# Moving a softmax reciprocal, splitting the tile tables and reordering tile loads in a two-layer adaLN kernel

## The chip, the cores and the metric

The program runs on one core of a Trainium2 chip. The core has five engines with their own instruction streams: TensorE (PE, with its weight loads shown as PEld), VectorE (DVE), ScalarE (ACT), GpSimd (POOL) and SyncE (SP). They meet only through semaphores, and each takes its instructions strictly in program order. SP, ACT and POOL also issue the DMA transfers. The metric is the time of one execution in microseconds (us), lower is better; the median of several runs is compared.

## The reference

Two adaLN layers over 8 batches of 256 tokens of width 256. Layer 0 is causal attention with 32 heads, then a gated feed-forward net with a Hadamard transform. Layer 1, which the change is about, is this (cut):

```python
k_lin = (q @ Wk + bk).reshape(*lead, HKV, DH)            # HKV = 1, DH = 128, 16 query heads share it
v_lin = (q @ Wv + bv).reshape(*lead, HKV, DH)
scores = jnp.einsum('...jd,...id->...ji', qx, kx) / DH   # qx, kx, vx from v_lin, k_lin, v_lin
attn = jax.nn.softmax(scores, axis=-1)
out = jnp.einsum('...jk,...kd->...jd', attn, vx)
out = out.reshape(*lead, HQ * DH) @ Wo + bo
...
scores = jax.nn.softmax(x @ gate_w.T, axis=-1)           # 16 experts, 6 taken per token
topk_w, topk_ids = lax.top_k(scores, TOP_K)
combine = jnp.einsum('tk,tke->te', topk_w / topk_w.sum(-1, keepdims=True), one_hot(topk_ids))
out = sum over e of combine[:, e] * swiglu(x, w13[e], w2[e]) + swiglu(x, sw13, sw2)   # routed + shared
```

## The kernel before

**Stages.** Layer 0 runs in eight turns, one per batch (`turn0` of each engine). Layer 1's attention and routing of earlier batches are threaded into these turns as `chain` steps, at places written out by hand. A final part (tables `FIN_*`) does the last layer 0 feed-forward, and the steps of batches 5 and 6. Then comes the feed-forward of layer 1, a loop over steps q = -2 ... 144 that every engine runs in its own program order: q < 32 are the 16 shared tiles of 128 tokens in two halves each (NSH = 32), q >= 32 are 112 routed tiles of 128 rows, each for one expert (NT = 112). The last steps of batches 6 and 7 (B6, B7) are threaded into the shared part by the tables `SH_PE`, `SH_DVE`, `SH_ACT`.

**One step.** In step q TensorE transposes the rows of the tile two steps ahead (L2041), multiplies gate and up for q+1 (L1982), transposes hid of q (L2013) and multiplies down for q-1 (L1982). VectorE makes the low half of the rows two steps ahead (x_low, L1532, every second step in the shared part), the products of q+1 (L1343, L1346 or L1350), the low half of hid (L1358, L1360), then what `SH_DVE` lists for q, then the low half of one expert weight half (`low_half`, L1368). ScalarE does tanh, the high halves, the copy of the tile's result (L1003), the entries of `SH_ACT` and the high half of a weight half (`high_half`, L1014). The weights of 32 halves are converted in place from the raw values of a DMA: 22 of them (`late_at`) at q = 6 ... 27, the last ten (halves 0 to 9, two raw areas RAW[0] and RAW[1], both loaded at q = 33) at q = 36 ... 45 by `LAST_AT`. RAW[1] lies over the token rows (`HR`) that GpSimd sends to the experts, so its load waits until all sends have landed (`sent`).

**Routing tables.** At q = 17 VectorE does `place` of batch 7, which releases GpSimd's last twelve sends (L687), and then `tables` (14 instructions; the last sets `tab_ready`) and `onehot` (three instructions of 128 x 1792), 17 instructions without a pause, then `low_half`; its next x_low is in step 18. The gate and up product of step 19 on TensorE (for tile half 20) waits for that x_low.

**SP's queue.** After the last shared row load SP loads routed tiles (`load_tile`: reads the table entry, waits, issues; four slots, so tile i >= 4 waits for tile i-4 to be transposed and for its weights, `weighted`, to be read). Tiles 0 to 3 alternate with the stores of shared results 13, 14, 15 (L621), each of which waits for its result (`y1_done`). Then eight loads of gate rows, 128 KB each (L624), then tile 4 and the rest.

**Layer 1 softmax.** ScalarE takes exp with row sums (L861), VectorE the reciprocal (L1476) and two multiplies of 128 x 256 (L1478); TensorE's transposition (`probsT`, L1711) waits for these (`p1_norm`). At the output projection VectorE adds the bias out of PSUM (L1482, one 128 x 512 instruction).

## Time and profile before

| | us |
|---|---|
| median of 3 runs | 1130.54 |
| lowest, highest run | 1122.22, 1133.53 |
| profiled execution, its own time | 1124.66 |
| its span, first to last instruction | 1122.9 |
| PE, DVE, ACT, POOL busy in it | 942.5, 710.4, 460.0, 455.9 |

The profiled execution is read by lines (groups of instructions), windows (busy time of each engine in a stretch), the timeline (instructions in order of time, with the idle time before one and what ended it in brackets) and the waits. TensorE's mean granted clock over the span is 0.881 of full.

### The profile page before, as it was taken

Reading aid. Unit: us, or ns where it says so; the run is one execution under the profiler, and the core shown is the slowest. Engines: PE = TensorE matmul, PEld = TensorE weight load, DVE = VectorE, ACT = ScalarE, POOL = GpSimd, SP = SyncE. Lnnn points to the kernel's source line nnn. Section 1 sums busy time; section 2 is a strip of 40 time slices with the busy share of each in tenths; the row PEclk is TensorE's granted clock in tenths of the full one; section 3 lists DMA queues with packets and bytes.
Section 4 is the critical chain, followed back from the end, with each engine's and each line's share of the span. In section 5 each row is a group of like instructions: output and inputs, shape, how many; then the busy total and the mean of one; then the engine's idle time right before and its main releaser. Section 6 shows DMA issues by size and latency. Waiting matters only on the chain. (4 is left out here: it accounts for less than half of the span.)

```text
span 1122.9 us, 21170 instructions
## 1 busy us (share of the span) xinstructions
PE 942.5 (84%) x6577; PEld 749.7 (67%) x6577; DVE 710.4 (63%) x2200; ACT 460.0 (41%) x1120; POOL 455.9 (41%) x479
## 2 busy tenths in 40 slices
PE   1579969899899889889889988686969999999960
PEld 0435746658658657657657668586968999999950
DVE  0671645746736756757748745488838777777747
ACT  0314324263343352353352434254527555555530
POOL 0133014150351561451352444453217676666750
PEclk9866979989869789789789898698979999999985
DMA  9981752705500010100100101652266777777768
GB/s 365 315 262 47 228 165 86 259 12 188 174 23 17 35 52 6 53 32 11 48 33 16 43 32 59 223 208 90 91 195 124 128 125 128 126 129 127 127 102 263
DMA packets 73049, 133.33 MB, mean 119 GB/s; under 512 B 8144, under 2 KB 63312, under 8 KB 71520
## 3 DMA queue, kind: packets, MB, share of 16 engines
q0 software_dynamic: 20736, 28.85, 14.8%
q1 hardware_dynamic: 42528, 50.69, 14.5%
q10 hardware_dynamic: 9680, 52.45, 13.8%
q8 instruction: 59, 0.97, 0.4%
q14 instruction: 46, 0.38, 0.1%
HBM read 96.27 MB, written 77.64 MB: 155 GB/s over the span
## 5 line engine op out<-in xcount | busy, mean ns | idle before, releaser
L761 POOL DMA_INDIRECT ffn_sums<-tile_y,tile_index x112 | 176.4, 1575 | 116.6 <-ACT tile_y L1003 52.0
L1982 PE MATMUL psum<-moe_weights,hT_ffn_high 128*128 (+1 forms) x576 | 135.8, 359 | 14.6 <-DVE hT_ffn_low L1532 14.6
L1237 DVE TENSOR_REDUCE minus_max<-psum 128x2 f32<-128x512 f32 (+1 forms) x192 | 119.1, 683 | 36.1 <-PE psum L1834 28.8
L658 POOL TENSOR_TENSOR hid_low<-hid,hid_high 128x256 fp32r<-128x256 f32 x64 | 46.8, 731 | 197.8 <-ACT hid_high L814 197.8
L687 POOL DMA_INDIRECT expert_rows<-token_rows,places x96 | 99.4, 1036 | 49.8 <-DVE places L1420 25.5
L717 POOL TENSOR_SCALAR_AFFINE_SELECT probs<-probs 128x512 f32<-128x512 f32 x128 | 82.0, 654 | 91.9 <-ACT probs L944 68.6
L1982 PEld LDWEIGHTS psum<-moe_weights,hT_ffn_high 128*128 128x128 f32 x576 | 94.6, 197 | 20.6 <-issue 11.8
L1982 PE MATMUL psum<-moe_weights,hid_high 88*128 (+1 forms) x576 | 106.2, 307 | 0.0
L944 ACT ACTIVATE probs<-psum 128x1024 f32<-128x1024 f32 x64 | 65.6, 1025 | 80.0 <-PE psum L1902 79.9
L1311 DVE COPY ctx_raw<-psum 128x256 f32<-128x256 f32 x64 | 27.1, 423 | 110.5 <-PE psum L1889 110.2
L980 ACT ACTIVATE hid<-psum 128x176 f32<-128x176 f32 x144 | 45.8, 318 | 93.4 <-PE psum L1982 93.1
L1982 PEld LDWEIGHTS psum<-moe_weights,hid_high 88*128 88x128 f32 x576 | 79.8, 196 | 0.6 <-issue 0.5
L1902 PE MATMUL psum<-q_stack,k_stack 26*128 26x512 f32 x128 | 55.5, 518 | 29.0 <-DVE minus_max L1237 14.5
L1532 DVE TENSOR_TENSOR hT_ffn_low<-psum,hT_ffn_high 128x256 fp32r<-128x256 f32 x128 | 54.2, 423 | 39.6 <-ACT hT_ffn_high L1011 39.4
L1343 DVE SCALAR_TENSOR_TENSOR hid<-hid,psum 128x176 f32<-128x176 f32 x144 | 48.3, 335 | 46.9 <-ACT hid L980 46.5
L1982 PE MATMUL psum<-moe_weights,hT_ffn_low 128*128 (+1 forms) x288 | 71.5, 330 | 0.0
L1587 PE MATMUL psum<-hT_ffn_high,w_high 128*128 128x256 f32 x256 | 62.1, 328 | 5.0 <-ACT hT_ffn_high L801 2.7
L2041 PE MATMUL psum<-ident,tile_rows 128*128 128x128 f32 x256 | 52.9, 289 | 14.5 <-DMA tile_rows<-expert_rows 9.2
L988 ACT ACTIVATE hid_high<-psum 88x256 fp32r<-88x256 f32 x144 | 54.8, 381 | 12.3 <-PE psum L2013 11.8
L1003 ACT ACTIVATE tile_y<-psum 128x256 f32<-128x256 f32 x112 | 43.1, 385 | 38.0 <-PE psum L1982 38.0
L1982 PE MATMUL psum<-moe_weights,hid_low 88*128 (+1 forms) x288 | 58.6, 286 | 0.0
L1011 ACT ACTIVATE hT_ffn_high<-psum 128x256 fp32r<-128x256 f32 x128 | 48.7, 381 | 23.6 <-PE psum L2041 13.4
(264 smaller groups left out, 2263.9 us busy)
## 6 DMA issues: line engine op xcount, KB each, us to landing
expert_rows<-in_padrows ACTq DMA_DIRECT2D x8, 4608.0 KB, 24.8
tile_rows<-expert_rows SPq DMA_DIRECT2D x112, 144.0 KB
acc_rows<-ffn_sums SPq DMA_DIRECT2D x24, 256.0 KB, 6.3
ffn_sums<-in_padrows ACTq DMA_DIRECT2D x2, 2048.0 KB, 36.1
moe_raw<-in_moe ACTq DMA_DIRECT2D x3, 1216.0 KB, 11.9
moe_raw<-in_moe ACTq DMA_DIRECT2D x2, 1824.0 KB, 14.0
setup_area<-in_wmod SPq DMA_DIRECT2D x2, 1536.0 KB, 12.8
moe_raw<-in_moe ACTq DMA_DIRECT2D x1, 2432.0 KB, 26.0
```

The source lines that it names most:

```text
L687: po.indirect_dma_start(xs[:, :], bass.IndirectOffsetOnAxis(ap=IDX[par][:, tt, k:k + 1], axis=0), HR[:, par, tt, :], None).then_inc(sent[p ...
L717: po.affine_select(out=pr, in_=pr, compare_op=ALU.is_ge, fill=0.0, base=0, pattern=[[0, REP], [1, P]], channel_multiplier=-1).then_inc(s[" ...
L761: po.indirect_dma_start(acc[i % SUMS][:, :], bass.IndirectOffsetOnAxis(ap=IX[:, i:i + 1], axis=0), YS[:, i % 4, :], None, compute_op=ALU.a ...
L944: nc.scalar.activation(PR[g % 2][:, 0:4 * T], SPA, ACT.Exp, scale=SC0).then_inc(s["exp_done"], 1)
L988: nc.scalar.activation(HH[q % 3][0:HK, :], BK[h_bank(q)][0:HK, 0:T], ACT.Copy, scale=0.5 if q < NSH else 1.0).then_inc(s["high"], 1)
L1011: nc.scalar.activation(HFH[:, u % 2, :], BK[a_bank(u)][:, 0:D], ACT.Copy).then_inc(s["x_high"], 1)
L1237: dve.tensor_reduce(to, B_MAX[gg].rearrange("p (r t) -> p r t", r=REP if u == 0 else 2), AX.X, ALU.max, negate=True).then_inc(s["max_done" ...
L1532: dve.tensor_tensor(HFL[:, u % 2, :], BK[a_bank(u)][:, 0:D], HFH[:, u % 2, :].bitcast(F32), ALU.subtract)\
L1587: ins = mm(out, w[wi], m[mi], start=first, stop=last)
L1902: ins = mm(SPA[:, i * 512:(i + 1) * 512], KST[R, c, 0:P], QST[R, c, 2 * i:2 * i + 2, :], start=True, stop=True)
L1982: ins = mm(out, x(k, xs_), w(k, ws), start=(first and n == 0), stop=(last and n == 5), skip_group_check=True)
L2041: ins = nc.tensor.transpose(BK[a_bank(u)][:, k * P:(k + 1) * P], XT[:, u % 4, k * P:(k + 1) * P], ident)
```

## The change

It has four parts. (1) VectorE no longer multiplies the probabilities by the reciprocal; `probsT` waits for exp (`exp1`), and the bias add becomes two instructions that take the PSUM result times the reciprocal plus the bias. (2) The tables come in five pieces: five instructions at q = 17, nine at q = 18 (`tables2`), and the three one-hot instructions at q = 19, 21 and 23. (3) SP issues tiles 0 to 3 first, then the three shared stores, then tile 4 on; the eight gate row loads come one each behind tiles 24, 32, ... 80. (4) RAW[1] is loaded at q = 22, where ScalarE now waits for all sends, and only RAW[0] at q = 33; the ten conversions are at q = 28 to 33 and 39 to 42 instead of 36 to 45.

```diff
-                  11: [("norm2", B7)], ... 17: [("place", B7), ("tables", B7)]}
+                  11: [("norm2", B7)], ... 17: [("place", B7), ("tables", B7)], 18: [("tables2", B7)],
+                  19: [("from_start", B7)], 21: [("past_end", B7)], 23: [("onehot", B7)]}
-        LAST_AT = list(range(4, 4 + LATE_AT))
+        LAST_AT = [-4, -3, -2, -1, 0, 1, 7, 8, 9, 10]
...
             for i in range(4):
                 load_tile(i)
-                if i < 3:
-                    y = NTT - 3 + i
-                    sp.wait_ge(s["y1_done"], y + 1)
-                    sp.dma_start(acc[0][y * P:(y + 1) * P, :], YB[y % 2][:, :]).then_inc(sh_stored[y % 2], 16)
-            sp.wait_ge(s["onehot"], 1)
-            for b in range(NB):
-                sp.dma_start(GBALL[:, b, :], spread(gate_rows[1, b:b + 1, 1, :], 0, P)).then_inc(gates_stored, 16)
+            for y in range(NTT - 3, NTT):
+                sp.wait_ge(s["y1_done"], y + 1)
+                sp.dma_start(acc[0][y * P:(y + 1) * P, :], YB[y % 2][:, :]).then_inc(sh_stored[y % 2], 16)
             for i in range(4, NT):
                 load_tile(i)
+                if i % 8 == 0 and i // 8 - 3 in range(NB):
+                    b = i // 8 - 3
+                    if b == 0:
+                        sp.wait_ge(s["onehot"], 1)
+                    sp.dma_start(GBALL[:, b, :], ...).then_inc(gates_stored, 16)
...
+                if q == NSH - 10:
+                    for par in range(2):
+                        act.wait_ge(sent[par], 16 * TT * TOPK * (NB // 2))
+                        act.wait_ge(kept[par], 16 * (NB // 2))
+                    act.dma_start(RAW[1][:, :, 1, :], moe[:, SHH:LATE_AT, :]).then_inc(ld_last, 16)
                 if q == NSH + 1:
                     act.wait_ge(s["low"], G0 + NSH)
                     act.wait_ge(s["down_used"], G0 + NSH)
-                    (the two waits above, then loads of RAW[1] and RAW[0])
+                    act.dma_start(RAW[0][:, :, 1, :], moe[:, 0:SHH, :]).then_inc(ld_last, 16)
                 if q - NSH in LAST_AT:
-                    act.wait_ge(ld_last, 32)
-                    high_half(LATE_AT - 1 - LAST_AT.index(q - NSH))
+                    n = LATE_AT - 1 - LAST_AT.index(q - NSH)
+                    act.wait_ge(ld_last, 16 if n >= SHH else 32)
+                    high_half(n)
...
                 if what == "softmax":
                     wait(dve, s["exp1"], b, TT, TT)
                     order(dve, dve.reciprocal(RDN1, DEN1))
-                    for tt in range(TT):
-                        ins = dve.tensor_scalar(x1(b)[:, tt, :], x1(b)[:, tt, :], RDN1[:, tt:tt + 1], None, ALU.mult)
-                    ins.then_inc(s["p1_norm"], 1)
                 if what == "wo":
                     wait(dve, s["wo1_ps"], b, 1, 1)
-                    dve.tensor_tensor(x1(b)[:, :, :], bank1("wo", b)..., spread(BO1...), ALU.add)
+                    for tt in range(TT):
+                        ins = dve.scalar_tensor_tensor(x1(b)[:, tt, :], bank1("wo", b)[:, tt * D:(tt + 1) * D],
+                                                       RDN1[:, tt:tt + 1], BO1[:, :], ALU.mult, ALU.add)
...
                 if what == "probsT":
-                    wait(pe, s["p1_norm"], b, 1, 1)
+                    wait(pe, s["exp1"], b, TT, TT)
```

## Rows read from the trace of the kernel before

**Rows 1.** The page's first line: the span.
```profile
span 1122.9 us, 21170 instructions
```

**Rows 2.** Windows: start:end and length, each engine's busy us, granted clock, DMA share, GB/s.
```profile
811.87:868.10 56.23, 45.78 (x273) 42.16 (x273) 33.43 (x129) 27.57 (x77) 22.53 (x13) 0.85 0.62 157
868.10:1077.26 209.16, 209.05 (x1505) 198.74 (x1505) 155.06 (x660) 119.38 (x376) 145.51 (x95) 1.00 0.76 126
779.29:787.25 7.96, 0.01 (x1) 0.04 (x1) 7.62 (x14) 0.98 (x2) 6.44 (x6) 0.62 0.32 108
787.25:791.13 3.88, 3.88 (x17) 3.76 (x17) 2.78 (x8) 1.30 (x3) 2.98 (x3) 0.50 0.32 114
795.11:799.32 4.21, 4.21 (x32) 3.96 (x31) 3.84 (x11) 3.15 (x9) 0.00 (x0) 1.00 0.30 101
832.00:844.00 12.00, 10.65 (x51) 10.08 (x50) 4.57 (x21) 4.07 (x12) 3.68 (x3) 0.57 1.03 342
```

**Rows 3.** Timeline of PE: start, us, line; idle before and its releaser in brackets.
```profile
811.87 0.43 PE L2041 MATMUL psum<-ident,tile_rows 128*128 128x128 f32 x2
...
818.59 0.64 PE L2041 MATMUL psum<-ident,tile_rows 128*128 128x128 f32 x2 [2.29 <-DMA tile_rows<-expert_rows]
826.18 0.69 PE L2041 MATMUL psum<-ident,tile_rows 128*128 128x128 f32 x2 [3.69 <-DMA tile_rows<-expert_rows]
...
845.76 0.38 PE L2041 MATMUL psum<-ident,tile_rows 128*128 128x128 f32 x2
...
868.10 0.41 PE L2041 MATMUL psum<-ident,tile_rows 128*128 128x128 f32 x2
```

**Rows 4.** Timeline of SP's queue: its stores, tile loads and gate row loads.
```profile
807.60 0.36 SPq L614 DMA_DIRECT2D tile_rows<-expert_rows  x1
...
815.72 0.35 SPq L614 DMA_DIRECT2D tile_rows<-expert_rows  x1
...
824.00 0.35 SPq L614 DMA_DIRECT2D tile_rows<-expert_rows  x1
824.39 3.75 SPq L624 DMA_DIRECT2D gate_rows_all<-gate_rows  x8
828.96 5.32 SPq L614 DMA_DIRECT2D tile_rows<-expert_rows  x5
```

**Rows 5.** Timeline of DVE at q = 17: tables, one-hot, the weight half.
```profile
776.91 0.42 DVE L1432 TENSOR_TENSOR tile_y<-psum,route_tables 128x256 f32<-128x256 f32 x1
...
778.95 0.23 DVE L1438 TENSOR_SCALAR tile_ends<-tile_ends,route_tables 128x16 f32<-128x16 f32 x1
...
780.73 2.02 DVE L1453 TENSOR_TENSOR tile_onehot<-route_tables,tile_ends 128x1792 bf16<-128x1792 f32 x1
...
785.96 0.80 DVE L1368 TENSOR_TENSOR moe_weights<-moe_raw,moe_weights 128x608 fp32r<-128x608 f32 x1
```

**Rows 6.** Timeline of POOL: the longest and the last of batch 7's twelve sends.
```profile
781.07 2.50 POOL L687 DMA_INDIRECT expert_rows<-token_rows,places  x1 [0.30 <-issue]
...
794.01 0.96 POOL L687 DMA_INDIRECT expert_rows<-token_rows,places  x1 [0.30 <-issue]
```

**Rows 7.** DMA in the window 796.5 to 800: all packets, and those of SP and ACT (q1).
```profile
DMA packets 279, 0.26 MB, mean 75 GB/s; under 512 B 30, under 2 KB 278, under 8 KB 278
...
q1 hardware_dynamic: 278, 0.25, 23.4%
```

**Rows 8.** L1478: count, duration in ns (min/median/max), span of starts, shapes.
```profile
L1478 DVE TENSOR_SCALAR xn<-xn,softmax x12: 339/629/3465, 250.1 to 656.0; 128x256 f32<-128x256 f32 x12
```

**Rows 9.** L1711 on PE: idle before it, us and times, until:
```profile
  DVE xn L1478: 3.4, 3
```

**Rows 10.** Lines of DVE by form: the bias add, and a PSUM operation with a per-row factor.
```profile
L1350 DVE SCALAR_TENSOR_TENSOR hid<-hid,route_tables,psum 128x176 f32<-128x176 f32 x112 | 44.6, 398 | 4.0
L1482 DVE TENSOR_TENSOR xn<-psum,bo 128x512 f32<-128x512 f32 x6 | 4.1, 681 | 0.0
```

**Rows 11.** Timeline of PE: the wait behind batch 7's bias add and normalisation.
```profile
757.37 1.09 PE L1574 MATMUL psum<-ident,xn 128*128 128x128 f32 x4 [2.78 <-DVE xn L1099]
```

More of the change, by code:

```diff
@@ L428, in adaln_two_layers @@
             "xT_ps", "x_high", "x_low", "weighted", "tab_ready", "onehot",
-            "kv1_ps", "kv1_done", "v1T_ps", "v1_done", "s1_ps", "nmb1", "exp1", "p1_norm", "pT1_ps", "pT1_done",
+            "kv1_ps", "kv1_done", "v1T_ps", "v1_done", "s1_ps", "nmb1", "exp1", "pT1_ps", "pT1_done",
             "o1_ps", "o1_done", "wo1_ps", "wo1_read",
@@ L482, in adaln_two_layers @@
                   4: [("max", B7), ("route2", B6)], 5: [("softmax", B7)], 6: [("place", B6)], 10: [("wo", B7), ("wo_add", B7), ("mean2", B7)],
-                  11: [("norm2", B7)], 13: [("max2", B7)], 14: [("route", B7)], 15: [("route2", B7)], 17: [("place", B7), ("tables", B7)]}
+                  11: [("norm2", B7)], 13: [("max2", B7)], 14: [("route", B7)], 15: [("route2", B7)], 17: [("place", B7), ("tables", B7)], 18: [("tables2", B7)],
+                  19: [("from_start", B7)], 21: [("past_end", B7)], 23: [("onehot", B7)]}
         SH_ACT = {-1: [("modulate2", B6)], 0: [("modulate", B7)], 1: [("exp2", B6)], 2: [("kv", B7)], 3: [("row", B6)], 4: [("v", B7)],
@@ L1051, in _ @@
                     act.wait_ge(s["down_used"], G0 + NSH)
-                    for par in range(2):
-                        act.wait_ge(sent[par], 16 * TT * TOPK * (NB // 2))
-                        act.wait_ge(kept[par], 16 * (NB // 2))
-                    for n in (1, 0):
-                        lo, hi = RAWS[n]
-                        act.dma_start(RAW[n][:, :, 1, :], moe[:, lo:hi, :]).then_inc(ld_last, 16)
+                    act.dma_start(RAW[0][:, :, 1, :], moe[:, 0:SHH, :]).then_inc(ld_last, 16)
                 if q - NSH in LAST_AT:
-                    act.wait_ge(ld_last, 32)
-                    high_half(LATE_AT - 1 - LAST_AT.index(q - NSH))
+                    n = LATE_AT - 1 - LAST_AT.index(q - NSH)
+                    act.wait_ge(ld_last, 16 if n >= SHH else 32)
+                    high_half(n)
         @block.vector
@@ L1429, in tables @@
                 lt = RFL[:, F_LT - off:F_LT - off + EXP * EXP].rearrange("p (e f) -> p e f", e=EXP)
-                col = RFL[:, F_COL - off:F_COL - off + 1]
                 tiles, ends, starts, done = (TE[:, i, :] for i in range(4))
@@ L1437, in tables, with tables2 @@
                 st(dve, dve.tensor_tensor(starts, ends, tiles, ALU.subtract))
+            def tables2(st):
+                off = F_ROW
+                col = RFL[:, F_COL - off:F_COL - off + 1]
+                tiles, ends, starts, done = (TE[:, i, :] for i in range(4))
                 st(dve, dve.tensor_scalar(done, ends, col, None, ALU.is_le))
@@ L1446, in tables, with onehot @@
                 dve.tensor_scalar(TAB[:, 1:2], TS[:, 3:4], float(EXP - 1), None, ALU.add).then_inc(s["tab_ready"], 1)
-            def onehot(st):
+            def onehot(st, n):
                 at = spread(RFL[:, 0:NT].rearrange("p (i a) -> p i a", a=1), 2, EXP)
                 ends, starts = (spread(TE[:, i:i + 1, :], 1, NT) for i in (1, 2))
-                st(dve, dve.tensor_tensor(OH[:, :, :], at, starts, ALU.is_ge))
-                st(dve, dve.tensor_tensor(OHT, at, ends, ALU.is_ge))
-                dve.tensor_tensor(OH[:, :, :], OH[:, :, :], OHT, ALU.subtract).then_inc(s["onehot"], 1)
-                dve.wait_ge(s["onehot"], 1)
+                if n == 0:
+                    st(dve, dve.tensor_tensor(OH[:, :, :], at, starts, ALU.is_ge))
+                if n == 1:
+                    st(dve, dve.tensor_tensor(OHT, at, ends, ALU.is_ge))
+                if n == 2:
+                    dve.tensor_tensor(OH[:, :, :], OH[:, :, :], OHT, ALU.subtract).then_inc(s["onehot"], 1)
+                    dve.wait_ge(s["onehot"], 1)
             def chain(what, b):
@@ L1476, in chain @@
                     order(dve, dve.reciprocal(RDN1, DEN1))
-                    for tt in range(TT):
-                        ins = dve.tensor_scalar(x1(b)[:, tt, :], x1(b)[:, tt, :], RDN1[:, tt:tt + 1], None, ALU.mult)
-                    ins.then_inc(s["p1_norm"], 1)
                 if what == "wo":
                     wait(dve, s["wo1_ps"], b, 1, 1)
-                    dve.tensor_tensor(x1(b)[:, :, :], bank1("wo", b).rearrange("p (t d) -> p t d", t=TT),
-                                      spread(BO1[:, :].rearrange("p (a d) -> p a d", a=1), 1, TT), ALU.add)\
-                        .then_inc(s["wo1_read"], 1)
+                    for tt in range(TT):
+                        ins = dve.scalar_tensor_tensor(x1(b)[:, tt, :], bank1("wo", b)[:, tt * D:(tt + 1) * D],
+                                                       RDN1[:, tt:tt + 1], BO1[:, :], ALU.mult, ALU.add)
+                    ins.then_inc(s["wo1_read"], 1)
                 if what == "wo_add":
@@ L1504, in chain @@
                     tables(order)
-                    onehot(order)
+                if what == "tables2":
+                    tables2(order)
+                if what in ("from_start", "past_end", "onehot"):
+                    onehot(order, ("from_start", "past_end", "onehot").index(what))
             start0(0)
```

1 line of the change is left out of this document (added).

## The prediction

> **What bounds the kernel now.** I read the windows first, then the chain of work that ended last, then the timeline where TensorE had holes. The span is 1122.9 us of an execution of 1124.66 [rows 1]. From the 18th routed tile on nothing is to be won: 209.16 us with TensorE busy for 209.05 at a granted clock of 1.00 [rows 2], which is 94 tiles at 2.225 us (868.10 to 1077.26, the 18th transposition to the last one). A reader should see that the change cannot touch that pace and look for what comes before it. Two places have holes. In the first, 779.29 to 787.25, TensorE does nothing for 7.96 us while VectorE is busy 7.62 [rows 2]: the tables and one-hots run from 776.91 to 785.96 in one piece [rows 5], and the x_low that the next gate and up product needs stands behind them in VectorE's order. The step after it ran at the clock level of half speed (0.50) and took 3.88 us [rows 2]; two steps at full clock, 795.11 to 799.32, took 4.21, so 2.1 each, and the wake-up cost 1.8. The second place is 811.87 to 868.10, 17 tiles in 56.23 us [rows 2, 3]. At 2.225 they would take 37.8, so 18.4 us are lost there, with waits of 2.29 and 3.69 on the tile loads in front of the third and fourth transposition [rows 3] and a stretch, 832 to 844, with the DMA engines full (1.03) and the clock at 0.57 [rows 2]. A third, small place is layer 0: three of its turns have TensorE wait for the probability multiplies, 3.4 us together [rows 9].
>
> **The change part by part.** First the multiplies. L1478 takes 0.34 to 3.47 us in layer 0 [rows 8]. The change deletes it, so the three waits go: -3.4. The other three layer 0 turns show no such wait of the matmuls. What is late next is exp itself, which came before the multiplies already, so I take -3.0, between 0 (something else ends at the same moment) and -3.4. In exchange the bias add, 0.68 us in one instruction [rows 10], becomes two with a per-row factor. The trace has no such instruction of 256 columns; the nearest, with 176 columns out of PSUM and a per-row factor, takes 0.40 [rows 10], so one costs between 0.40 and 0.40 x 256/176 = 0.58, a pair 0.80 to 1.16, which is +0.1 to +0.5 per batch. In seven batches it is hidden behind TensorE's own work; if that cover were gone it would cost up to 3.5. For batch 7 it is on the path, because TensorE then waits 2.78 us for the normalisation behind it [rows 11]: +0.3.
>
> Second the tables. The 17 instructions cost what they cost: five for 2.0 (776.91 to 778.95), nine for 1.8 (to 780.73), the one-hots for 5.2 (to 785.96) [rows 5]. Only 2.0 stay in step 17; 7.0 move to steps 18, 19, 21 and 23. They are not free there. In two steps of this part VectorE is busy 3.84 of 4.21 [rows 2], so it has 0.37 to spare per pair of steps, and TensorE itself is busy all 4.21. What can be won is only VectorE time that the old order wasted: in the slow window after the hole it was busy 2.78 of 3.88 [rows 2], 1.1 idle, and five pairs of steps (17 to 26) have 5 x 0.37 = 1.85 to spare. So the upper bound of this part is -2.95; the lower is 0, when each piece makes its own small hole.
>
> Third, ScalarE's new wait in step 22. Behind it stand the tanh of step 24's tile half, the high halves of step 23 and the next x_high, and for these wait VectorE and then TensorE. Twelve sends must have landed; the last is issued at 794.01 and takes 0.96 [rows 6], and from 796.5 on all packets but one are those of SP and ScalarE (278 of 279) [rows 7], so they land at about 796.5. When does ScalarE come? The end of step 18 was at 779.29; four steps of 2.1 give 787.7, and of the 5.8 of work put into steps 18 to 21 (1.8 + 2.0 + 2.0) two pairs of steps swallow 0.7 and TensorE's work already under way about 1, which leaves some 4: it comes at about 792. The sends do not come earlier, as `place` still stands in front of the tables. So ScalarE waits about 4 us, of which VectorE's own backlog (the last one-hot, 1.1, and a step or so of 1.9) covers 3. That takes 1 to 2 of the 2.95 back. I take -1.0 for tables and wait together, between +2 and -2.95.
>
> Fourth SP's order. Tiles 0 to 3 no longer wait for results 13 to 15. From the first load at 807.60 on they are issued 1.24 apart (five loads in 5.32) [rows 4], so the fourth is out at 811.3 instead of 824.00, and lands 2.2 to 2.9 later (824.00 to 826.18, 815.72 to 818.59) [rows 3, 4], before TensorE needs it. The eight gate row loads, 3.75 us of SP's queue [rows 4], go to places in the even stretch, where SP's four slots are filled well ahead; if that cover were gone each would cost 0.5. What is late next is tile 4: its load now stands behind the store of result 15, and that exists at the end of step 32, three steps of 2.2 and a copy of 0.4 behind the first transposition (call that T), so T + 7.0; with the store and the table entry the load is out at T + 8.2 and lands at T + 10.4 to 11.1, where TensorE wants it at T + 8.9. Wait 1.5 to 2.2: 1.8. Tile 5 follows 1.24 later, ahead of its need by about 1, but RAW[0] (4 halves x 128 x 2432 bytes = 1.25 MB) is loaded from T + 9 on; at the 342 GB/s of the full stretch [rows 2] that is 3.6 us of all DMA engines: between 0 and 2.6 late, I take 1.0. Before, RAW[0] and RAW[1], 3.1 MB, and the gate rows, 1 MB, fell together there. RAW[1] now moves in steps 22 to 25, where the DMA share is 0.30 [rows 2]; the next shared rows have their two tiles of lead. One wake-up at half clock: 1.5 (1.8 measured). Conversions: while they ran in routed steps, nine tiles took 22.34 us (845.76 to 868.10) [rows 3], 0.26 each above the even pace. Of the ten, six now fall in steps 32 to 42, and those of steps 30 and 31 have routed x_low and weights beside them: 8 x 0.26 = 2.0. The other two are hidden in steps 28 and 29, where VectorE had no weight half before; uncovered they cost 0.8 each. Losses left: 1.8 + 1.0 + 1.5 + 2.0 = 6.3, so this part gives 18.4 - 6.3 = -12.1, between -6 and -16.
>
> For tile 5 the Trainium skill has a rule, in "DMA: Bandwidth & Descriptors", section "Queues, rings and completion order": each DMA engine takes turns, packet by packet, between the queues that have work. SP's tile load would then share with ScalarE's RAW[0] and not stand behind it. By that rule the wait of tile 5 would be nil and the sum 1.0 lower; the wait of the fifth to sixth tile in the full stretch does not settle it, since the gate rows stood ahead on SP's own queue there.
>
> Sum: -3.0 + 0.3 - 1.0 - 12.1 = -15.8. 1124.66 - 15.8 = 1108.9. The median of the runs shown lies 5.9 above the profiled execution; I add half of that: **1112 us**.
>
> **The rivals.** (a) ScalarE's wait is the new bound. Two one-hots stood beside the longest send, 2.50 us instead of 0.96 [rows 6]. In pieces they could meet more sends; three more such meetings are 3 x 1.54 = 4.6, all of it in ScalarE's wait: 1112 + 4.6 = 1116.6. For it: wait and sends are both new neighbours. Against it: the same three one-hots, the same twelve sends. The Trainium skill ("SBUF — State Buffer", section "Who interferes with whom") says that a VectorE instruction with two inputs in SBUF and a GpSimd one that reads SBUF block each other, whichever is second; the one-hots have two such inputs, and the row of 2.50 agrees.
>
> (b) The loads stay late: the hole is only moved from tile 3 to tile 4 and 5, and the DMA engines stay full through RAW[0]. Then the fourth part gives 6: 1112 + 6.1 = 1118. For it: tile 4's load still waits for result 15. Against it: it was four loads that waited, now one, and 2.9 MB less in the full stretch.
>
> (c) A clean start: no wait at tile 5, no wake-up, conversions in the waits, tables at their bound: 1112 - 1.0 - 1.5 - 1.0 - 1.95 - 0.4 = 1106; with tile 4's wait gone too, 1104.
>
> (d) Slower: the small holes of steps 19 to 25 keep TensorE at half clock until the routed tiles run evenly. One step then costs 1.8 more [rows 2]. Behind the hole the clock came back within one to two steps; from the ninth such step on (15.8 / 1.8) all is lost, and at 20 steps (19 to tile 6) it is 1112 + 36 = 1148. For it: 832 to 844 had 0.57 with TensorE busy 10.65 of 12. Against it: the tight steps of 795.11 to 799.32 had 1.00 [rows 2].
>
> (e) It does nothing: every gain is eaten by DMA waits, about 1127.
>
> **How the numbers follow.** Chances: forecast 0.57 (its own range 1106 to 1117), (a) 0.11, (b) 0.12, (c) 0.13, (d) 0.03, (e) 0.04. The range of 8 in 10 takes the forecast, (a), most of (c) and half of (b): 1102 to 1119. One per cent of the median is 11 us, about what can be told from no change; that puts the border at 1119. Faster: forecast 0.55, (a) 0.08, (b) 0.05, (c) 0.12, so 0.80. Slower: 0.03. Within 1%: 0.17.
>
> **What would show it.** In the changed profile: no L1478; no hole above 3 us between steps 17 and 26, but several of 0.5 to 2.5, and ScalarE idle for about 4 before step 23's tanh; the first four tile loads about 1.2 apart, the fifth behind the last shared store, with a wait of 1 to 2 at the fifth transposition and hardly one before; the first to the 18th transposition in about 44 us, then 2.225 per tile as before. I am wrong if ScalarE's wait makes a hole of 5 or more, if the clock in steps 19 to 32 lies near 0.5, or if the loads of tiles 4 to 7 still cost over 8 us.

## The result, and the profile after

The changed kernel took 1120.38 us (median of four runs, 1107.22 to 1123.61) beside 1129.65 of the kernel before: a ratio of 0.990, 95% interval 0.985 to 0.994. Measured once more, on another chip, it took 1113.61 (six runs, 1106.68 to 1125.44) beside 1130.10: 0.984, 0.978 to 0.990. All ten runs together have a median of 1117.8. Ratios and their intervals here leave out runs counted as slow (more than 1.5 per cent above the fastest of their kernel) while medians take all runs, so a ratio is not the quotient of two medians (0.974 for the SP version below, where the medians make 0.981). So the change is faster by 1.0 and 1.6 per cent, about what was forecast, but the first median lies 1.4 above the upper end of the range, and the profiled execution (1123.61) is only 1.05 faster than that of before. Where the rest went is the question.

Two executions of the changed kernel have a trace: the profiled one, called "after" here, and one of the second measurement, "again" (1109.95). In the changed kernel the shared and routed transposition (L2041 before) is L2053, gate and up (L1982) L1994, x_low (L1532) L1544, the sends (L687) L689, the tile loads (L614) L615. The stretches between transpositions, by the timeline of PE; the last three columns add up to the time:

| stretch | before | after | again |
|---|---|---|---|
| start to first shared transposition | 714.44 | 720.64 | 706.28 |
| first to 11th (step 18's) | 61.95 | 64.83 | 64.78 |
| 11th to first routed one (steps 18 to 29) | 35.48 | 38.02 | 38.16 |
| first to 18th routed one | 56.23 | 43.66 | 44.30 |
| 18th to last | 209.16 | 209.21 | 209.16 |
| the rest of the execution | 47.40 | 47.25 | 47.27 |

After: +6.20 + 2.88 + 2.54 - 12.57 + 0.05 - 0.15 = -1.05. Again: -8.16 + 2.83 + 2.68 - 11.93 - 0.13 = -14.71.

Windows of after (columns as in [rows 2]): the stretch of the tables, the routed start and the even part.

```profile
785.47:823.49 38.02, 30.00 (x183) 28.26 (x181) 31.02 (x76) 19.05 (x49) 15.52 (x12) 0.87 0.42 139
823.49:867.15 43.66, 39.88 (x275) 37.16 (x273) 33.39 (x130) 26.70 (x75) 20.99 (x13) 0.96 0.61 132
867.15:1076.36 209.21, 209.19 (x1506) 198.41 (x1505) 155.25 (x659) 119.65 (x376) 145.62 (x95) 1.00 0.77 131
```

The even part is untouched (209.21 against 209.16). In the routed start TensorE is busy 39.88 instead of 45.78 at a granted clock of 0.96 instead of 0.85: the same matmuls in fewer microseconds. Of the 12.57 won there 6.67 are idle time and 5.90 busy time. Behind the 11th shared transposition only the stretch of the tables got longer (by more than 0.05). Its window before, and the hole in the timeline of PE before:

```profile
776.39:811.87 35.48, 27.45 (x181) 26.25 (x181) 30.13 (x73) 17.74 (x46) 14.35 (x12) 0.84 0.27 92
787.25 1.51 PE L1982 MATMUL psum<-moe_weights,hT_ffn_high 128*128 128x352 f32 x4 [7.96 <-DVE hT_ffn_low L1532]
```

The timeline of PE of after there, with each wait of TensorE in brackets:

```profile
789.98 0.88 PE L1994 MATMUL psum<-moe_weights,hT_ffn_high 128*128 128x352 f32 x4 [2.25 <-DVE hT_ffn_low L1544]
797.43 0.88 PE L1994 MATMUL psum<-moe_weights,hT_ffn_high 128*128 128x352 f32 x4 [1.66 <-DVE hT_ffn_low L1544]
803.45 0.88 PE L1994 MATMUL psum<-moe_weights,hT_ffn_high 128*128 128x352 f32 x4 [0.22 <-DVE hT_ffn_low L1544]
809.59 0.39 PE L2025 MATMUL psum<-ident,hid 128*88 128x128 f32 x2 [2.83 <-DVE hid_low L1361]
811.75 1.32 PE L1994 MATMUL psum<-moe_weights,hT_ffn_high 128*128 128x352 f32 x4 [1.06 <-DVE hT_ffn_low L1544]
```

The one hole of 7.96 us [rows 2] became five, 8.02 together: 4.13 behind the pieces of the tables, 3.89 behind ScalarE's wait. The wait itself, in the timeline of ScalarE:

```profile
807.58 0.38 ACTq L1055 DMA_DIRECT2D moe_raw<-in_moe  x1
808.06 0.32 ACT L982 ACTIVATE hid<-psum 128x176 f32<-128x176 f32 x1 [3.80 <-DMA expert_rows<-token_rows,places]
```

In the timeline of DVE the same wait shows up one instruction later, and ahead of it VectorE has nothing left to do:

```profile
786.68 0.42 DVE L1434 TENSOR_TENSOR tile_y<-psum,route_tables 128x256 f32<-128x256 f32 x1
...
794.12 2.01 DVE L1462 TENSOR_TENSOR tile_onehot<-route_tables,tile_ends 128x1792 bf16<-128x1792 f32 x1
...
800.14 2.01 DVE L1464 TENSOR_TENSOR tile_y<-route_tables,tile_ends 128x1792 bf16<-128x1792 f32 x1
...
808.41 0.34 DVE L1346 SCALAR_TENSOR_TENSOR hid<-hid,psum 128x176 f32<-128x176 f32 x1 [3.33 <-ACT hid L982]
```

Windows of after between the transpositions of steps 18, 20, 22, 24 and 26 show what the holes did to the clock:

```profile
785.47:792.28 6.81, 4.56 (x32) 4.34 (x31) 6.26 (x25) 3.46 (x9) 4.02 (x5) 0.94 0.30 105
792.28:800.30 8.02, 6.36 (x32) 5.95 (x32) 7.61 (x17) 3.49 (x9) 6.50 (x6) 0.71 0.38 125
800.30:805.42 5.12, 4.90 (x32) 4.69 (x32) 4.68 (x7) 1.97 (x5) 4.51 (x3) 0.86 0.33 110
805.42:815.16 9.74, 5.85 (x32) 5.29 (x31) 5.77 (x14) 4.31 (x11) 0.50 (x1) 0.84 0.72 246
```

Each window holds the same 32 matmuls, which take 4.21 at full clock [rows 2]. Here they took 4.56, 6.36, 4.90 and 5.85. The sum above 4 x 4.21 is 4.83: that is what the lower of TensorE's two clock levels took, beside the holes. Over the whole stretch TensorE is idle as long as before (8.02, before 35.48 - 27.45 = 8.03); what is longer is its busy time, 30.00 instead of 27.45. So in after the stretch is longer by the clock alone: the idle time is the same, but in five pieces. (Again: 7.18 idle, 30.98 busy.)

The routed start, in the timeline of SP's queue (before: [rows 4]):

```profile
819.45 3.68 SPq L615 DMA_DIRECT2D tile_rows<-expert_rows  x4
823.18 7.97 SPq L621 DMA_DIRECT2D ffn_sums<-shared_y  x3
831.95 2.63 SPq L615 DMA_DIRECT2D tile_rows<-expert_rows  x3
```

Four tile loads go out together, then three stores, then tile 4. In the timeline of PE (before: [rows 3]) tiles 0 to 3 wait for nothing, and tiles 4 and 5 do:

```profile
830.21 0.39 PE L2053 MATMUL psum<-ident,tile_rows 128*128 128x128 f32 x2
834.04 0.44 PE L2053 MATMUL psum<-ident,tile_rows 128*128 128x128 f32 x2 [1.44 <-DMA tile_rows<-expert_rows]
838.36 0.44 PE L2053 MATMUL psum<-ident,tile_rows 128*128 128x128 f32 x2 [1.95 <-DMA tile_rows<-expert_rows]
```

Last, layer 0. Its eight turns are numbered by their batch, 0 to 7; a turn begins with its first query product. "After" reaches the shared part 14.36 later than "again", though both are the same program. Of that 6.8 lie in turn five (84.67 against 77.90) and 6.9 between the start of the last turn and the first shared transposition. Windows of after: turns five and six, then two stretches of the last turn.

```profile
430.17:514.84 84.67, 78.17 (x529) 56.18 (x528) 50.24 (x148) 31.89 (x67) 33.98 (x46) 0.82 0.09 30
514.84:593.97 79.13, 71.98 (x529) 53.02 (x528) 50.05 (x148) 31.96 (x67) 31.50 (x44) 0.89 0.10 33
613.97:633.97 20.00, 17.02 (x116) 12.87 (x117) 14.70 (x31) 6.66 (x17) 7.68 (x9) 0.84 0.12 41
633.97:653.97 20.00, 20.00 (x105) 12.60 (x104) 7.34 (x36) 7.50 (x13) 6.15 (x10) 0.56 0.09 28
```

The same stretches, counted from each turn's start, in the windows of "again":

```profile
429.55:507.45 77.90, 70.73 (x529) 51.67 (x527) 49.56 (x148) 31.96 (x67) 33.83 (x46) 0.91 0.10 33
507.45:586.50 79.05, 71.89 (x529) 52.85 (x528) 50.06 (x148) 32.01 (x67) 31.54 (x44) 0.89 0.10 33
606.50:626.50 20.00, 17.05 (x116) 12.28 (x117) 15.52 (x38) 6.73 (x17) 8.01 (x11) 0.84 0.12 41
626.50:646.50 20.00, 19.65 (x154) 12.32 (x152) 8.59 (x36) 10.56 (x20) 10.23 (x15) 0.90 0.13 42
```

From 20 to 40 us into the last turn the sums of the two agree (116 matmuls, 17.02 and 17.05 busy, 0.84), but not the course: 20.7 us into it the same matmul (L1658) takes 0.41 in the timeline of PE of after and 0.28 in that of again, where the clock falls for a moment too, but 14 us later. In the next 20 us TensorE is busy for 20.00 and 19.65; at a clock of 0.90 it does 154 matmuls, at 0.56 105. A turn in which this happens is longer by 5.6 to 6.8. I call it a slip of the clock.

And two turns of the kernel before (four and five):

```profile
351.00:432.17 81.17, 73.13 (x528) 53.50 (x527) 53.72 (x149) 32.01 (x67) 33.82 (x46) 0.87 0.09 32
432.17:513.89 81.72, 73.31 (x528) 53.39 (x527) 53.12 (x149) 32.12 (x67) 33.88 (x46) 0.87 0.09 32
```

### The profile page after: what moved, and what is told of

The parts are those of the page before. It is cut to its first block and busy times, and to the rows that moved or that the text cites. A ratio compares the mean times of both kernels' runs of the same rounds, so it can differ in the third digit from the quotient of the medians.

```text
span 1121.8 us, 21173 instructions
## 1 busy us (share of the span) xinstructions
PE 955.0 (85%) x6577; PEld 759.5 (68%) x6577; DVE 698.1 (62%) x2192; ACT 460.0 (41%) x1120; POOL 454.9 (41%) x479
## 5 line engine op out<-in xcount | busy, mean ns | idle before, releaser
L1994 PE MATMUL psum<-moe_weights,hT_ffn_high 128*128 (+1 forms) x576 | 135.2, 358 | 10.1 <-DVE hT_ffn_low L1544 9.9
L689 POOL DMA_INDIRECT expert_rows<-token_rows,places x96 | 100.0, 1042 | 51.9 <-DVE places L1423 27.6
L1994 PE MATMUL psum<-moe_weights,hid_high 88*128 (+1 forms) x576 | 106.5, 308 | 0.0
L1994 PEld LDWEIGHTS psum<-moe_weights,hT_ffn_high 128*128 128x128 f32 x576 | 94.3, 196 | 16.4 <-issue 7.9
L1914 PE MATMUL psum<-q_stack,k_stack 26*128 26x512 f32 x128 | 58.2, 541 | 28.9 <-DVE minus_max L1240 14.5
L1994 PEld LDWEIGHTS psum<-moe_weights,hid_high 88*128 88x128 f32 x576 | 80.0, 196 | 0.6 <-issue 0.5
L1544 DVE TENSOR_TENSOR hT_ffn_low<-psum,hT_ffn_high 128x256 fp32r<-128x256 f32 x128 | 54.1, 423 | 30.9 <-ACT hT_ffn_high L1013 30.9
L1994 PE MATMUL psum<-moe_weights,hT_ffn_low 128*128 (+1 forms) x288 | 71.8, 332 | 0.0
L2053 PE MATMUL psum<-ident,tile_rows 128*128 128x128 f32 x256 | 52.5, 287 | 9.4 <-DMA tile_rows<-rows_kept 5.8
L990 ACT ACTIVATE hid_high<-psum 88x256 fp32r<-88x256 f32 x144 | 54.7, 380 | 12.7 <-PE psum L2025 12.1
L1994 PE MATMUL psum<-moe_weights,hid_low 88*128 (+1 forms) x288 | 59.3, 289 | 0.0
L2025 PE MATMUL psum<-ident,hid 128*88 128x128 f32 x288 | 56.6, 279 | 3.1 <-DVE hid_low L1361 2.8
## 6 DMA issues: line engine op xcount, KB each, us to landing
setup_area<-in_wmod SPq DMA_DIRECT2D x2, 1536.0 KB, 12.1
```

Source lines behind the costliest of these rows:

```text
L689: po.indirect_dma_start(xs[:, :], bass.IndirectOffsetOnAxis(ap=IDX[par][:, tt, k:k + 1], axis=0), HR[:, par, tt, :], None).then_inc(sent[p ...
L990: nc.scalar.activation(HH[q % 3][0:HK, :], BK[h_bank(q)][0:HK, 0:T], ACT.Copy, scale=0.5 if q < NSH else 1.0).then_inc(s["high"], 1)
L1544: dve.tensor_tensor(HFL[:, u % 2, :], BK[a_bank(u)][:, 0:D], HFH[:, u % 2, :].bitcast(F32), ALU.subtract)\
L1914: ins = mm(SPA[:, i * 512:(i + 1) * 512], KST[R, c, 0:P], QST[R, c, 2 * i:2 * i + 2, :], start=True, stop=True)
L1994: ins = mm(out, x(k, xs_), w(k, ws), start=(first and n == 0), stop=(last and n == 5), skip_group_check=True)
L2025: ins = nc.tensor.transpose(BK[h_bank(q)][0:HK, k * P:(k + 1) * P], HB[q % 3][:, k * HK:(k + 1) * HK], ident)
```

## The experiments

A slip moves one execution by 6 to 7 us, more than most parts of this change are worth. So each kernel is read in two ways: by its runs, and, in its trace, by the length from the 11th shared to the 18th routed transposition (91.71 before), which lies behind layer 0. Two traces of the same kernel agree in it to 0.8 (81.68 and 82.46 for the change). "Theory" names in the quoted expectations are explained there.

**The parts alone.** The softmax part:

```diff
-                    for tt in range(TT):
-                        ins = dve.tensor_scalar(x1(b)[:, tt, :], x1(b)[:, tt, :], RDN1[:, tt:tt + 1], None, ALU.mult)
...
+                        ins = dve.scalar_tensor_tensor(x1(b)[:, tt, :], bank1("wo", b)[:, tt * D:(tt + 1) * D], ...)
```

> Only the softmax part of the change (no probability multiplies, bias add with the reciprocal). Theory A (layer 0 gains what its waits were; the half-clock stretch of the changed kernel's last layer 0 turn is chance): about 3 us faster, ratio 0.997, no wait of the transposition L1711, the first shared transposition about 3 us earlier than 714.4 unless the clock falls by chance. Theory B (the shorter waits bring layer 0 to half clock every time): 3 to 8 us slower, a stretch of some 20 us at a clock near 0.5 in the last layer 0 turn again, the first shared transposition near 720.

Measured: 1130.49 (12 runs), ratio 1.001 (0.998 to 1.005). In its trace the turns four to six are 79.1, 77.9 and 79.1 long instead of 81.2, 81.7 and 81.8: 8.6 less; 4.57 of it are left at the first shared transposition (709.87 instead of 714.44), and nothing in the median. Its stretch behind layer 0 is 93.16.

The tables in pieces:

```diff
-                  17: [("place", B7), ("tables", B7)]}
+                  17: [("place", B7), ("tables", B7)], 18: [("tables2", B7)], 19: [("from_start", B7)], 21: [("past_end", B7)], 23: [("onehot", B7)]}
```

> Only the tables in five pieces. Theory A (the pieces can win only VectorE's idle time, and each wakes TensorE at half clock): shared steps 18 to 30 between 1 us shorter and 2 us longer than before (35.5 us from transposition 11 to 17 of the loop before), total within 2 us of before. Theory B (the piece is what hid the hole, and only ScalarE's wait spoiled it): 3 us shorter there, ratio 0.997.

Measured: 1127.93 (12 runs), ratio 1.000 (0.997 to 1.003). Windows of this kernel, from the 11th shared to the first routed and on to the 18th routed transposition:

```profile
781.56:814.89 33.33, 28.44 (x183) 26.87 (x181) 30.40 (x76) 18.23 (x47) 15.52 (x12) 0.90 0.30 98
814.89:873.21 58.32, 46.13 (x274) 42.83 (x273) 33.45 (x129) 27.30 (x76) 22.24 (x13) 0.82 0.59 152
```

The pieces win 2.15 (35.48 to 33.33) and the routed start gives 2.09 back (56.23 to 58.32). It does not give them back at the tile loads, for which TensorE waits 7.92 in all (9.25 before), but at the raw values of the last ten weight halves. Their loads go out at step 33, and the first conversion, in step 36, waits for them. The timelines of ACT and PE in this kernel, and then before:

```profile
847.43 0.71 ACT L1015 ACTIVATE moe_weights<-moe_raw 128x608 fp32r<-128x608 f32 x1 [3.65 <-DMA moe_raw<-in_moe]
849.55 1.54 PE L1994 MATMUL psum<-moe_weights,hT_ffn_high 128*128 x4 [3.77 <-DVE hT_ffn_low L1544]
844.62 0.71 ACT L1014 ACTIVATE moe_weights<-moe_raw 128x608 fp32r<-128x608 f32 x1 [0.38 <-DMA moe_raw<-in_moe]
846.74 0.94 PE L1982 MATMUL psum<-moe_weights,hT_ffn_high 128*128 x4 [0.59 <-DVE hT_ffn_low L1532]
```

ScalarE's wait there is 0.38 before, 4.13 with the softmax part alone, 3.65 here, 2.08 with SP's order alone and 3.27 with parts one to three. In every trace in which RAW[1] is loaded early it is gone.

SP's order:

```diff
             for i in range(4):
                 load_tile(i)
-                if i < 3:
...
+            for y in range(NTT - 3, NTT):
+                sp.wait_ge(s["y1_done"], y + 1)
```

> Only SP's order: four tile loads ahead of the shared stores, gate rows spread. Theory A (the queue order alone carries the gain of the routed start): the first to the 18th routed transposition in 45 to 48 us instead of 56.2, total 8 to 11 us faster, ratio 0.991. Theory B (it needs the earlier load of RAW[1], as 3.1 MB still fall together there): 51 to 54 us, total 2 to 5 faster.

Measured: 1118.39 (12 runs), ratio 0.993 (0.990 to 0.996), 36.57 and 47.96 for the two stretches, together 84.53. This is the part that carries the change: 7.18 of the 9.3 to 10.0 by which the change shortens the two.

Parts one to three, without the early load of RAW[1]:

```diff
-                if q == NSH - 10:
-                    for par in range(2):
-                        act.wait_ge(sent[par], 16 * TT * TOPK * (NB // 2))
...
-        LAST_AT = [-4, -3, -2, -1, 0, 1, 7, 8, 9, 10]
+        LAST_AT = list(range(4, 4 + LATE_AT))
```

> The whole change without its fourth part: both raw areas loaded at step 33 again and converted at steps 36 to 45, so ScalarE has no wait in step 22. Theory A (that wait costs 5 to 6 us in the shared part and saves 2 to 4 in the routed start): shared transpositions 11 to 17 in 33 to 34 us instead of 38.0, total 1 to 4 us faster than the whole change. Theory B (the wait is covered by VectorE's backlog): shared part as in the whole change, total 2 to 4 slower than it.

Measured: 1113.43 (6 runs), ratio 0.988 (0.983 to 0.993). Its windows, the same two stretches:

```profile
770.79:804.74 33.95, 27.81 (x183) 26.18 (x181) 30.24 (x76) 18.27 (x47) 14.59 (x12) 0.90 0.32 102
804.74:852.02 47.28, 40.58 (x274) 37.23 (x273) 33.64 (x129) 27.09 (x76) 22.49 (x13) 0.96 0.65 162
```

Together 81.23; the whole change has 81.68. The early load wins 3.62 in the routed start (TensorE's wait behind the raw values, 3.36 in this kernel, is gone) and its wait costs 4.07 ahead of it: nothing is left.

**The whole change again**, on the chip of the next three:

> The whole change again, for the clock of layer 0. Theory A (the half-clock stretch of 633 to 653 in the first profile is chance): the first shared transposition near 707 to 712 in this profile, and 12 us faster than before as measured. Theory B (it belongs to the change): near 720 again. Either way shared transpositions 11 to 17 take about 38 us and the first to the 18th routed one about 44.

Measured: 1113.61, as told above, and the first shared transposition at 706.28: the half-clock stretch does not come with every execution of the change.

**The wait at step 26** instead of 22:

```diff
-                if q == NSH - 10:
+                if q == NSH - 6:
...
-        LAST_AT = [-4, -3, -2, -1, 0, 1, 7, 8, 9, 10]
+        LAST_AT = [-1, 0, 1, 2, 3, 4, 7, 8, 9, 10]
```

> The whole change, but ScalarE's wait for the sends and the load of RAW[1] stand in step 26 instead of 22, and its six conversions in steps 31 to 36. Theory A (it is the wait of 3.8 us at that place that costs the shared part 4 to 5): no idle of ScalarE there, transpositions 11 to 17 in 33 to 34 us, the routed start as short as 44 to 45, total 3 to 5 us faster than the whole change. Theory B (the load itself, 1.9 MB among the shared rows, costs it): 37 to 38 us as before.

Measured: 1121.70 (6 runs), ratio 0.988 (0.983 to 0.994). ScalarE waits no more; 35.35 and 46.03, together 81.38. Of the 2.67 won ahead of the routed tiles 2.37 are lost behind the first of them. The first routed tile now comes late, which it does in no other trace: RAW[1], issued at 814.70, takes 8.6, and the tile's load goes out at 816.13 beside it. Timeline of PE in this kernel:

```profile
822.70 0.52 PE L2053 MATMUL psum<-ident,tile_rows 128*128 128x128 f32 x2 [2.36 <-DMA tile_rows<-expert_rows]
```

Behind it nine conversions fall in the steps from 32 on instead of six; that these take the 2.37 is not shown. By its runs this kernel is 8.1 above the change on the same chip and the next one 7.0, though both stretches together are no longer than in the change; the intervals of the ratios overlap, so the totals decide nothing about these two edits.

**The one-hots behind the sends:**

```diff
-                  19: [("from_start", B7)], 21: [("past_end", B7)], 23: [("onehot", B7)]}
+                  25: [("from_start", B7)], 27: [("past_end", B7)], 29: [("onehot", B7)]}
```

> The whole change with the one-hots in steps 25, 27 and 29, behind the sends; ScalarE's wait stays in step 22. Theory A (one-hots lengthen the sends): all twelve sends 0.96 to 1.4 us long, the last issued 15 to 16 us after the first instead of 18.9; ScalarE's idle at step 22 does not shrink as it also comes earlier, so the shared part gains 0 to 2 us. Theory B (the long sends are something else, DMA traffic): again two or three sends of over 2 us.

Measured: 1120.60 (6 runs), ratio 0.989 (0.984 to 0.994); 36.68 and 43.37, together 80.05. In the changed kernel two sends are long, both beside a one-hot. Timeline of POOL, after:

```profile
794.63 2.33 POOL L689 DMA_INDIRECT expert_rows<-token_rows,places  x1 [0.30 <-issue]
...
800.07 2.91 POOL L689 DMA_INDIRECT expert_rows<-token_rows,places  x1 [0.31 <-issue]
```

With the one-hots later no send takes over 1.21 and the last is issued 15.87 behind the 11th shared transposition instead of 19.08. Yet ScalarE waits as long as before, in its timeline of this experiment:

```profile
797.82 0.37 ACTq L1055 DMA_DIRECT2D moe_raw<-in_moe  x1
798.30 0.32 ACT L982 ACTIVATE hid<-psum 128x176 f32<-128x176 f32 x1 [3.83 <-DMA expert_rows<-token_rows,places]
```

It comes to the wait earlier by what the one-hots no longer take ahead of it. So the lengthened sends are real, but they don't make the wait, though the stretch is 1.3 to 1.5 shorter without them: it is there because twelve sends, however short, end later than step 22 begins.

**SP takes the load.** RAW[1] is loaded by SP behind the last shared row load, where only the store of a shared result stands between it and the first routed tile; ScalarE has no wait, and the one-hots are at steps 27 to 29:

```diff
+                if u == NTT - 1:
+                    for par in range(2):
+                        sp.wait_ge(sent[par], 16 * TT * TOPK * (NB // 2))
+                        sp.wait_ge(kept[par], 16 * (NB // 2))
+                    sp.dma_start(RAW[1][:, :, 1, :], moe[:, SHH:LATE_AT, :]).then_inc(ld_last, 16)
...
-                if q == NSH - 10:
...
+        LAST_AT = [0, 1, 2, 3, 4, 5, 7, 8, 9, 10]
```

> The whole change, but SP loads RAW[1] behind the last shared row load and waits there for the sends; ScalarE has no such wait; one-hots in steps 27 to 29, where no weight half is converted; the six conversions in steps 32 to 37. Theory A: shared transpositions 11 to 17 in 31 to 33 us, the routed start 45 to 46, total 4 to 7 us faster than the whole change, ratio to before near 0.985. Theory B (the DMA of 1.9 MB in front of the tile loads on SP's own queue makes the first tiles late): routed start 48 or more and no gain over the whole change.

Measured: 1108.43 (8 runs, four of 1100.95 to 1102.84 and four of 1114.01 to 1118.65), ratio 0.974 (0.969 to 0.979); 31.07 and 45.33, together 76.40.

Once more, with two variants on the same chip:

> The version with SP loading RAW[1] and one-hots at steps 27 to 29 once more, on the chip of its two variants. If its gain is one of the kernel: 1105 to 1112, ratio 0.969 to 0.980. If it was one of chance in which turns of layer 0 TensorE's clock falls: as far as the whole change, 1113 to 1121, ratio 0.984 to 0.990.

Measured: 1110.52 (6 runs), ratio 0.985 (0.980 to 0.991). Both times together it has 14 runs with a median of 1110.5, against 1117.8 for the ten of the change; the intervals of its two ratios only just fail to meet. Behind layer 0 its two traces agree in the sum. Windows of the second one:

```profile
775.42:805.47 30.05, 26.30 (x181) 25.18 (x181) 27.61 (x70) 17.66 (x46) 11.90 (x12) 0.95 0.55 186
805.47:851.62 46.15, 40.96 (x274) 37.99 (x273) 35.69 (x133) 27.44 (x76) 23.23 (x13) 0.94 0.56 119
```

Together 76.20, which is 5.5 to 6.3 below the change and 15.5 below the kernel before. Three things differ from the change, the queue, the place of the one-hots and that of the conversions, and no run parts them fully. The nearest are the one-hots behind the sends, whose first stretch is 5.6 to 6.6 longer with the wait on ScalarE, and parts one to three without any early load: 4.8 to 5.0 longer in all, of which 2.9 to 3.9 lie ahead of the routed tiles and 1.1 to 2.0 behind.

The same with the tables in one piece at step 17:

```diff
-                  17: [("place", B7), ("tables", B7)], 18: [("tables2", B7)], 27: [("from_start", B7)], 28: [("past_end", B7)], 29: [("onehot", B7)]}
+                  17: [("place", B7), ("tables", B7)]}
```

> The version with SP loading RAW[1], with the tables and one-hots in one piece in step 17 as in the kernel before. Theory A, the pieces are worth something once ScalarE has no wait: the hole of 8 us at step 18 is back and the eleventh to seventeenth transposition takes 33 to 35.5 us instead of 31.1, so 1111 to 1113, ratio 0.977 to 0.981. Theory B, the pieces are worth nothing, as alone on the kernel before (ratio 0.9999): 1108.4, ratio 0.974.

Measured: 1117.37 (6 runs), ratio 0.988 (0.983 to 0.993); 36.61 and 44.53, together 81.14. Its timeline of PE has the one large hole again, and the step behind it at the lower level (1.51 instead of 0.88):

```profile
789.83 1.51 PE L1982 MATMUL psum<-moe_weights,hT_ffn_high 128*128 128x352 f32 x4 [9.25 <-DVE hT_ffn_low L1532]
```

With the pieces, in the timeline of PE of the second trace of the SP version, three small ones are left: 0.72, 1.06 and 1.97. So the pieces, worth nothing alone, are worth 4.9 here by the trace (81.14 less 76.20). By the medians it is 6.9, by the ratios 2.8, and the intervals of these overlap, so the runs alone don't show it. Here the one-hots stand at steps 27 to 29, not where they stood alone. At the places where they stood alone, in company of SP's order and the softmax part, the pieces are worth 3.3 by the traces (84.53 of SP's order less 81.23 of parts one to three).

**The softmax part in company.** The change without it, and the SP version without it (the multiplies and the single bias add put back, as in the first diff of this section read backwards):

> The whole change without its softmax part (the multiplies of L1478 and the single bias add are back). Theory A, the softmax part shortens layer 0 by what the traces of its turns show (turns four to six 8.6 us shorter together) and this stays: the whole change at 1113.6 plus 8, so about 1121, a ratio to before near 0.992. Theory B, it is worth what the prediction took, 3.0 less 0.3: about 1116.3, ratio 0.988. Theory C, it is worth nothing, as alone on the kernel before (ratio 1.0012): about 1113.6, ratio 0.984.

> The version with SP loading RAW[1] behind the last shared rows and one-hots at steps 27 to 29, without the softmax part. Beside the same version with it (1108.4, ratio 0.974): Theory A (8.6 us that stay) 1116 to 1117, ratio 0.981; Theory B (2.7) 1111, ratio 0.976; Theory C (nothing) 1108.4, ratio 0.974.

Measured: 1117.39 (ratio 0.987, 0.982 to 0.992) and 1112.88 (0.986, 0.982 to 0.989), six runs each. Beside the same kernels with it (0.984 on another chip; 0.985 on the same) it is worth 2.4 us by the medians of the second pair (1112.88 less 1110.52) and 0.6 by their ratios. The half widths of those two ratios, 0.0054 and 0.0035, make 0.0064 together (root of the sum of squares), which is 7.2 us: a gain of 8.6 lies just outside, and between the prediction's 2.7 and nothing the runs do not decide.

## Why the prediction was right or wrong

**The routed start: right in size, and in mechanism for the tile loads.** It said 44 us for the first to the 18th transposition and -12.1; measured 43.66 and -12.57 (again: 44.30, -11.93). Tiles 0 to 3 go out 1.1 apart and none waits; tile 4 waits 1.44 where 1.8 was said. Tile 5 waits 1.95, not 1.0, within its bounds of 0 and 2.6. The DMA view of after from 832 to 839 shows its neighbour:

```profile
q10 hardware_dynamic: 526, 1.25, 54.6%
...
moe_raw<-in_moe ACTq DMA_DIRECT2D x1, 1216.0 KB, 6.7
```

ScalarE's load of RAW[0] was issued at 832.70 and took 6.7, so it landed at 839.4. Tile 5's load, the second of the three issued from 831.95 on, was in before that, as its transposition started at 838.36. So it neither stood behind RAW[0] nor went free of it. What sets its delay stays open: in all eleven traces with SP's new order tile 5 is transposed 5.1 to 6.2 behind the issue of its load, 5.5 and 5.1 where both raw areas are loaded beside it (SP's order alone, parts one to three), 5.3 in after with RAW[0] alone. The Trainium skill's turn by turn between queues ("DMA: Bandwidth & Descriptors", section "Queues, rings and completion order") fits the order of landing; the nil wait that I had drawn from it does not.

Two things in it were luck. The waits at the tiles are 3.4 where 2.8 was said, and all other losses 2.4 (43.66 less 17 x 2.225 less 3.4) where wake-up and conversions were to cost 3.5: two misses that cancel. And the early load of RAW[1] was counted as relief of the DMA engines at tile 5, while what it removed is the conversions' wait for raw values, 3.27 of ScalarE and 3.36 of TensorE in parts one to three, which no term had.

**Tables and ScalarE's wait: the step that failed.** Said: -1.0. Measured: +2.54 and +2.68. The signs that it named came: no hole above 3 (2.83), several smaller ones, ScalarE idle for 3.80 where about 4 was said, the load out 20.9 behind the start of the tables (19.6 said). They asked for the size of each hole and not for the sum. Wrong was that "VectorE's own backlog covers 3" of it. The backlog was spent before: VectorE stood idle for 3.33 of the 3.80, and TensorE for 2.83 and 1.06. Cover had been counted from work that the earlier holes had already let through. Second, the sum had no wake-up for this stretch, while the clock fell in all four windows behind the holes, 4.83 us of it, against 1.8 behind the one hole before. As the idle time of after came out the same, busy time at the lower level is the whole of the +2.54. Without the wait (parts one to three) the stretch is 33.95, which is -1.53, inside the bounds given for the pieces. Its idle time is 6.14 and its busy time 27.81, so the wait costs 1.88 of the one and 2.19 of the other. The bound of -2.95 holds at most for pieces at steps 17 to 23: with the one-hots at 27 to 29 the SP version has -4.41 and -5.43.

**The pieces alone, and the early load: each pays only in company.** The prediction added its terms. They don't add. The pieces' gain is given back at the conversions, which wait for raw values until RAW[1] is loaded early, and the early load's 3.6 go into its own wait on ScalarE. With the load on SP's queue no such wait is left, and the whole is shorter; how much of that is the queue and how much the place of the one-hots is not shown.

**Softmax: mechanism right, size wrong in both directions.** Said: -3.0 and +0.3. The three waits [rows 9] are gone, and the bias add pair takes 0.86 instead of 0.68, as the timeline of DVE in after shows, with a wait of TensorE of 2.96 behind it (2.78 before [rows 11]):

```profile
760.74 0.86 DVE L1491 SCALAR_TENSOR_TENSOR xn_attn<-psum,softmax,bo 128x256 f32<-128x256 f32 x2
```

But a turn without a slip is 2.1 to 3.8 shorter than before, 8.6 for three. TensorE's idle time in turns four to six, length less busy time, is 8.04, 8.41 and 8.48 before and 7.18, 7.17 and 7.16 again: 3.4 less, just the waits of [rows 9]. The other 5.2 are TensorE busy for less, at 0.89 to 0.91 instead of 0.87. That this part belongs to the waits is not shown: the trace of the tables alone has the multiplies, 3.65 more idle time than again in these turns, and only 1.06 more busy time (80.30, 78.69 and 81.77 long). And a turn with a slip is 84.7 long with the multiplies (turn four in the SP version without the softmax part) and without them (84.75, the same turn in the second trace of the SP version), so in such a turn the gain is nil. How many of the turns slip in one execution decides whether -8 or +6 comes out, as "again" and "after" show. That the slips come more often without the multiplies would explain why the part alone measures nothing. Counting turns two to seven that are over 5 us longer than the shortest of their number, the five traces with the multiplies have 6 slips and the nine without them 17, but the part alone has one, as the kernel before: too few to show it, and it stays open.

**The first ten shared tiles** had no term. They took 2.9 more after; but over all fourteen traces they take 61.7 to 64.9, and the SP version alone has both ends, 64.89 and 61.69 in its two traces. So it belongs to no part of the change.

**The median.** The sum of 1108.9 for the profiled execution is 1.0 below "again", but that is luck: the terms are wrong by 5.5, 3.7 and 2.8 against each other. The half of the 5.9 that was added for the median stood for the slips without knowing them; with them the ten runs reach from 1106.7 to 1125.4, and the median of four can lie above a range that ends at 1119, as the first did.

**The rivals.** (a) was right that ScalarE's wait would be a bound (about 4 us), wrong in that the one-hots make it: with sends of at most 1.21 it stayed 3.83. The Trainium skill's rule on VectorE and GpSimd ("SBUF — State Buffer", section "Who interferes with whom") agrees with the two sends of 2.33 and 2.91 beside the one-hots. The wait did not hang on it. (b) fell: the waits at tiles 4 and 5 are 3.4 together, not 12. (c), a clean start, did not come: tile 5 waited, and the SP version, though near its time (1108.4 and 1110.5 against 1104 to 1106), waits 2.7 and 4.4 at tiles 4 and 5 and has its gain ahead of the routed tiles. (d) fell for its place, the steps 19 to tile 6: no window between steps 18 and 26 is under 0.71. (e) fell.

## What to carry to other kernels

When a wait is moved onto an engine, ask what work its followers still have at that moment, counted after all the holes that come earlier, and look for a queue with nothing behind it: the same load behind the same sends cost 4 us on ScalarE, and on SP's queue no hole of TensorE goes with it. Small holes cost clock beside their length: 8.0 us of idle time went with 27.5 of busy time as one hole, and with 30.0 as five. Edits along one path don't add up; pieces that measure nothing alone were worth 3.3 and 4.9 us by the traces in company. To learn why a gain vanishes, look for the next wait that has grown: here it was not the tile loads but the raw values behind them. Where executions of one program differ by more than the edit is worth, compare stretches between two instructions that both kernels have, behind the place where they differ.

## What was not expected of the hardware

One program's turn five takes 77.90 us in one execution and 84.67 in another. In the last turn TensorE stays at about half of its clock (0.56 over 20 us, so mostly the 1.2 GHz level) while it is busy all the time, after a first 20 us that were alike to 0.01 us of busy time at a clock of 1.00. The run's time goes with it: of the second measurement's six runs two took 1106.68 and 1107.12 at a mean granted clock of 0.893 and 0.892, and one 1122.77 at 0.876; the longest, 1125.44, has 0.882. What sets it off, the traces do not show. The SP version without the softmax part was remarkably even, 1111.48 to 1114.64 in six runs, where with it the same kernel ran from 1103.56 to 1119.38.
